# Second-layer weight pieces loaded one behind another, first-layer weights on 128 partitions, diagonals on VectorE, steps re-placed

**Trace summary.** How to read it: one execution, slowest core, us unless ns; L and a number is a source line. 1 busy time by engine, 2 the same in 40 slices (tenths; PEclk the granted TensorE clock), 3 DMA queues, 4 the chain that set the end, 5 groups by cost and what they waited for, 6 DMA issues and landing times.

```text
span 111.7 us, 1936 instructions; the slowest of 8 cores (109.8 to 111.7 us)
## 1 busy us (share of the span) xinstructions
PE 99.5 (89%) x599; PEld 77.5 (69%) x599; DVE 74.1 (66%) x219; ACT 56.6 (51%) x186; POOL 75.5 (68%) x75
## 2 busy tenths in 40 slices
PE   2987917898959779999999999999999999999992
PEld 2766902543737458888688878888888788788991
DVE  3015624978599954699989298499898959970011
ACT  0511007599418771474584869874257767502111
POOL 1776003889888999989999999985966987720000
PEclk9999999999999999999999999999999999999999
DMA  0565799411000114600000217999791000000000
GB/s 8 95 173 138 170 273 327 151 9 18 6 3 12 17 24 141 205 1 4 6 3 3 26 45 185 314 329 307 220 331 40 0 3 0 0 6 0 0 6 0
DMA packets 8895, 10.05 MB, mean 90 GB/s; under 512 B 4322, under 2 KB 7482, under 8 KB 8757
## 3 DMA queue, kind: packets, MB, share of 16 engines
q1 hardware_dynamic: 7809, 9.09, 28.0%
q10 hardware_dynamic: 404, 0.66, 2.3%
q0 software_dynamic: 672, 0.17, 2.1%
HBM read 9.75 MB, written 0.13 MB: 88 GB/s over the span
## 4 chain that ended last, share of the span: by engine, by line
PE 74%; DMA 13%; issue 4%; DVE 4%; ACT 2%; SPq 1%; POOL 0%; DVEq 0%; ACTq 0%
PE strip L925 14%; PE strip L926 13%; PE strip L929 13%; PE acc L885 10%; DMA w_raw<-in_L_rec_f 7%; PE strip L911 6%; DMA found<-in_tables,rows 5%; PE strip L942 4%; PE acc L958 4%; DVE z L578 2%; DMA ids_sb<-in_ids 2%; PE acc L871 2%; DVE scaled L611 2%; PE strip L976 1%; ACT product L735 1%
## 5 line engine op out<-in xcount | busy, mean ns | idle before, releaser
L611 DVE SCALAR_TENSOR_TENSOR scaled<-strip,x_t,scaled 128x128 f32<-128x128 f32 x136 | 37.1, 340 | 2.3 <-PE strip L929 1.4
L473 POOL DMA_INDIRECT found<-in_tables,rows x21 | 23.9, 1137 | 13.0 <-PE strip L911 8.3
L925 PE MATMUL strip<-w_hi,x_hi 128*128 128x512 f32 x70 | 30.5, 436 | 0.0
L735 ACT ACTIVATE product<-strip,x_t 128x128 f32<-128x128 f32 x80 | 22.7, 372 | 12.8 <-PE strip L929 12.6
L489 POOL TENSOR_TENSOR added<-added,product 128x512 f32<-128x512 f32 x20 | 26.2, 1310 | 2.6 <-ACT product L735 1.6
L929 PE MATMUL strip<-w_hi,x_lo 128*128 128x512 f32 x70 | 27.3, 390 | 0.0
L926 PE MATMUL strip<-w_lo,x_hi 128*128 128x512 f32 x70 | 27.2, 388 | 0.0
L925 PEld LDWEIGHTS strip<-w_hi,x_hi 128*128 128x128 f32 x70 | 13.2, 188 | 3.0 <-issue 0.3
L929 PEld LDWEIGHTS strip<-w_hi,x_lo 128*128 128x128 f32 x70 | 13.2, 188 | 2.9
L885 PE MATMUL acc<-z,w 117*128 117x256 f32 (+1 forms) x70 | 14.2, 340 | 1.1 <-DVE z L578 0.6
L926 PEld LDWEIGHTS strip<-w_lo,x_hi 128*128 128x128 f32 x70 | 13.2, 188 | 2.8
(11 more groups left out here) (81 smaller groups left out, 102.1 us busy)
## 6 DMA issues: line engine op xcount, KB each, us to landing
w<-in_L_rec_f SPq DMA_DIRECT2D x1, 2496.0 KB, 13.5
w_raw<-in_L_rec_f SPq DMA_DIRECT2D x4, 512.0 KB, 9.2
shifted<-x_fields SPq DMA_DIRECT2D x6, 273.0 KB
wt<-in_W_top SPq DMA_DIRECT2D x1, 768.0 KB, 14.8
wt<-in_W_top SPq DMA_DIRECT2D x1, 512.0 KB, 15.5
w_raw<-in_L_rec_f SPq DMA_DIRECT2D x1, 448.0 KB, 11.0
found<-in_tables,rows POOLq DMA_INDIRECT x21, 2.9
w<-in_w_upper ACTq DMA_DIRECT2D x1, 234.0 KB
```

The lines of the kernel that those rows point to most:

```text
L473: pool.indirect_dma_start(out=found[:, n, :], out_offset=None, in_=a["tables"][:, :], in_offset=bass.IndirectOffsetOnAxis(ap=rows[:, n:n + ...
L611: dve.scalar_tensor_tensor(into, strip[:, slot_of_strip(q) % Y_BANKS, j, :], x0_t[:, u, f:f + 1], onto, ALU.mult, ALU.add).then_inc(scale_ ...
L735: last = act.activation(into[:, j, :], strip[:, slot_of_strip(q) % Y_BANKS, j, :], ACT.Copy, scale=x0_t[:, u, f:f + 1])
L925: pe.matmul(into, x1_hi[:, columns], hi, start=True, stop=False)
```

**Starting point.**

| | before |
|---|---|
| median of 3 runs | 114.38 us (114.08 to 114.38) |
| the profiled execution's own time | 113.51 us |
| its span, first to last instruction, slowest core | 111.7 us |
| spans of the 8 cores | 109.8 to 111.7 us |
| PE busy | 99.5 us (89%) |
| POOL busy | 75.5 us (68%) |
| DVE busy | 74.1 us (66%) |
| ACT busy | 56.6 us (51%) |
| PE's granted clock, that core | 0.999 |

**Task.**

```python
e = stack([tbl_f[ids[:, f]] for f in range(39)])       # (512, 39, 16)
xk, outs = e, []
for W in (f0, f1, f2):                                 # (39*39, 128), (128*39, 128) twice
    z = einsum('bfd,bgd->bfgd', e, xk).reshape(b, f * g, d)
    xk = einsum('bpd,pm->bmd', z, W)                   # (b, 128, 16)
    outs.append(xk)
h = concatenate([sum(concatenate(outs, 1), -1), dense_ctx], 1)   # (512, 400)
h = relu(h @ W_top1 + b_top1)                          # 512
h = relu(h @ W_top2 + b_top2)                          # 256
y = h @ W_top3
```

**Patch.**

`w0` and its mirror get 128 partitions in place of 117 (the added rows are zeros, the matmuls read the first 117). SP issues `w1` piece 0 as before, waits until the rest of `w0` has landed, issues piece 1, waits until group 1 is gathered, and issues pieces 2 to 4. The diagonals of subs 1 to 7 go from POOL at the start of a sub to DVE at strip 5 of the sub. ACT gets one more strip in sub 5 (and so one more product to add for POOL), and some of its strips change places. Gathers of groups 3 and 4, the low part of the last `w1` piece on POOL, the high and low parts of `w1`, and the plans of groups 1 to 4 change their places. At the start there are two warm-up matmuls fewer, and one more ahead of the strips.

```diff
-BY_ACT = ((0, 2, 3, 5, 7), (0, 2, 4, 6, 7), (0, 2, 5, 7), (0, 2, 4, 6, 7), (0, 2, 3, 5, 7), (0, 1, 3, 6), (0, 2, 5, 7), (0, 1, 4, 7))
+BY_ACT = ((0, 2, 3, 5, 8), (0, 2, 4, 6, 7), (0, 2, 5, 7), (0, 2, 3, 5, 7), (0, 2, 4, 6, 8), (0, 2, 4, 6, 7), (0, 2, 5, 7), (0, 2, 4, 6))
...
-HIGH_W1_AT = {0: 0, 1: 1, 4: 2, 6: 3, 15: 4}
-LOW_W1_AT = {1: 0, 4: 1, 8: 2, 11: 3}
+HIGH_W1_AT = {0: 0, 1: 1, 5: 2, 7: 3, 12: 4}
+LOW_W1_AT = {1: 0, 2: 1, 5: 2, 11: 3}
...
+DIAG_AT = {STRIPS * u + 5: u for u in range(1, SUBS)}
...
-WARM_UP = 18
+WARM_UP = 16
...
-WARM_X1 = 2
+WARM_X1 = 3
...
-GATHERS_IN = {(0, 0): 2, (0, 1): 3, (1, 0): 1, (1, 2): 2, (2, 0): 1, (2, 1): 1}
-W1_BY_POOL_IN = {(1, -1): 0}
+GATHERS_IN = {(0, 0): 2, (0, 1): 5, (1, 1): 1, (2, -1): 2}
+W1_BY_POOL_IN = {(0, 2): 0}
...
-    1: Plan(split=2, thrice=3, tiles=(3, 5), products=(4, 6), x0_t=7, kept=7, layer0=(8, 8), x1=8),
-    2: Plan(split=8, thrice=10, tiles=(13, 15, 16, 18), products=(13, 15, 17, 18), x0_t=10, kept=10, layer0=(18, 18, 19, 19), x1=19),
-    3: Plan(split=18, thrice=None, tiles=(), products=(21, 26, 29, 34), x0_t=22, kept=23, layer0=(27, 35, 35, 37), x1=38),
-    4: Plan(split=43, thrice=None, tiles=(), products=(47, 49, 51, 54), x0_t=48, kept=48, layer0=(53, 54, 56, 56), x1=58),
+    1: Plan(split=3, thrice=4, tiles=(4, 5), products=(4, 6), x0_t=7, kept=7, layer0=(8, 8), x1=8),
+    2: Plan(split=8, thrice=10, tiles=(11, 15, 17, 18), products=(12, 15, 17, 18), x0_t=10, kept=10, layer0=(19, 19, 19, 19), x1=19),
+    3: Plan(split=20, thrice=None, tiles=(), products=(20, 22, 30, 33), x0_t=23, kept=25, layer0=(27, 36, 36, 38), x1=38),
+    4: Plan(split=36, thrice=None, tiles=(), products=(44, 48, 51, 53), x0_t=41, kept=43, layer0=(48, 53, 54, 58), x1=58),
...
-        w0 = sb("w0", [ROWS, T0, MAPS])
-        w0_mirror = sb("w0_mirror", [ROWS, T0, MAPS])
+        w0 = sb("w0", [P, T0, MAPS])
+        w0_mirror = sb("w0_mirror", [P, T0, MAPS])
...
-            for i in range(W1_PIECES):
+            load_w1(0)
+            sp.wait_ge(w0_rest_in, 32)
+            load_w1(1)
+            wait_gathered(sp, 1)
+            for i in range(2, W1_PIECES):
                 load_w1(i)
...
-            pool.wait_ge(mask_in, 16)
             later = GATHERS_BEHIND
             for u in range(SUBS):
-                if u:
-                    pool.wait_ge(x0_t_ready, group_of(u) + 1)
-
-                    at_least(pool, sums_done, u - DIAG_SLOTS + 1)
-                    diagonal(pool, u).then_inc(diag_ready, 1)
...
+                if q in DIAG_AT:
+                    u = DIAG_AT[q]
+                    dve.wait_ge(x0_t_ready, group_of(u) + 1)
+
+                    at_least(dve, sums_done, u - DIAG_SLOTS + 1)
+                    diagonal(dve, u).then_inc(diag_ready, 1)
...
-                    last = pe.matmul(acc0[:, 0:size], w0[:, t, :], z0[:, m % Z_SLOTS, size * k:size * k + size],
+                    last = pe.matmul(acc0[:, 0:size], w0[0:ROWS, t, :], z0[:, m % Z_SLOTS, size * k:size * k + size],
...
-        laid = np.zeros((*of_rows.shape, MAPS), w0_rows.dtype)
-        laid[of_rows >= 0] = w0_rows[of_rows[of_rows >= 0]]
+        laid = np.zeros((P, T0, MAPS), w0_rows.dtype)
+        laid[0:ROWS][of_rows >= 0] = w0_rows[of_rows[of_rows >= 0]]
```

**After the run.** The edit cost 3.4% of the run time.

The changed kernel is slower: the ratio of its time to that of before is 1.034, with a 95% interval of 1.029 to 1.039. Three of its six executions took 117.80, 117.89 and 117.95 us, four of the six of the kernel before 113.83 to 114.38 us, some 3.7 us less; the ratios in this document leave out executions in which some cores ran slower at a lower clock than the rest, as in the other three of the changed kernel (127.22 to 128.78 us, median of all six 122.59 us). The two others of the kernel before took 115.33 and 116.06 us. The profiled execution took 127.22 us, with cores 0 and 1 at a clock of 0.825, so it is read on core 2, whose span of 115.4 us is like those of the 117.8 us executions (up to 116.2 us).

A forecast was written before the change was run, and what follows sets the result against it. PE was taken to bound the kernel from 45 us on, so the gain lay ahead: 2.3 us from an earlier start plus 0.2 us from diagonals and re-placed steps, 2.5 us, 114.4 to 111.9 us, range 110.5 to 113.4.

The forecast's parts named there:

- the price of the diagonals: Subs 1 to 7: diagonals put 3.4 us on DVE; with the re-placed steps counted as 0.2 us of gain.
- the re-placed steps: The change's other moved work, counted together with the diagonals' move to DVE as 0.2 us of gain.
- The gain at the start: Ahead of the strips: later weight pieces held back, strips start near 14.9 us in place of 17.25 us, 2.3 us.
- the start of 14.9 us that was forecast: First strip: the first second-layer weight piece lands near 14.9 us, PE is ready at 14.7 us.
- The 5.1 us taken off GpSimd: Seven diagonals at 0.72 us leave POOL, which gives a strip to ACT; part of the 0.2 us gain.
- The path to a slower time: Middle strips: late pieces 2 to 4 stall them 2.5 us, diagonals on DVE stall too: 115.2 us; slower 0.07.
- DVE's diagonals stall a strip per sub: Second half of the slower path: diagonals on DVE hold up one strip in each sub; whole path 115.2 us.
- the sum: Whole forecast gain: 2.3 us at the start plus 0.2 us from diagonals and re-placed steps, 2.5 us.

The follow-up runs named there:

- the 1.88 us case: Changed kernel with GpSimd's low part of the last weight piece moved back to the start of sub 1; one execution, 117.61 us.

**Why the prediction was wrong.**

The forecast was 111.9 us, 2.5 us faster; measured were 117.8 to 118.0 us, slower by 3.4% (interval 2.9 to 3.9%).

**The main cause is one instruction, the diagonal of sub 1, on VectorE.** VectorE multiplies two operands that both lie in SBUF, and it stood still while GpSimd ran three operations in a row: 5.09 us in place of 0.48 us on core 2 (3.8 to 5.1 us on six of the eight cores, 2.7 and 1.6 us on the others). A product of the first layer stands behind it in VectorE's order, so PE (TensorE) waited 4.7 us, and behind the wait its granted clock was 0.50 for another 4.4 us. With that instruction alone moved two strips earlier, ahead of GpSimd's run, it took 0.48 us on every core and the clocks were 0.985 to 1.000; the best of four executions took 113.3 us in place of 117.8 us, and the middle of the eight cores' spans was 110.9 to 111.7 us in all four, in place of 114.9 to 115.4 us. With all seven diagonals back on GpSimd the kernel took 112.5 us.

**The step that failed** was the price of the diagonals: "7 x 0.48 = 3.4 us on DVE", counted with the re-placed steps as 0.2 us of gain. The 0.48 us was read at 14.4 us, where GpSimd was idle (it stood 8.28 us until 18.6 us), and was carried to places where GpSimd is busy 13.90 of 15 us. The trace of the kernel before already held the warning. On its slowest core the low part of x0, also a VectorE operation on two SBUF operands, took 1.78 us beside a GpSimd add, while the same form takes 0.42 us elsewhere:

```profile
30.44 1.78 DVE L559 TENSOR_TENSOR x_parts<-x,x_parts 39x256 fp32r<-39x256 f32 x1
30.65 1.27 POOL L489 TENSOR_TENSOR added<-added,product 128x512 f32<-128x512 f32 x1
```

VectorE's scaling operations, whose main operand lies in PSUM, kept their 0.34 us throughout. The Trainium skill states the rule in "SBUF — State Buffer", section "Who interferes with whom": a VectorE instruction with two SBUF inputs contends with a GpSimd instruction that reads SBUF, and the loser blocks. The traces here agree, with 0.48 us alone against 5.09 us beside GpSimd's operations. They add that a VectorE instruction can lose to several GpSimd operations one behind another.

**The gain at the start was too large and was read from one core.** The forecast counted 2.3 us from PE's wait of 2.92 us for the first weight piece. That wait was the slowest core's (core 5); on cores 0 to 3 it was 0 to 0.9 us, and those cores started their first strip at 15.1 to 16.0 us against 17.2 us. The loads changed alone bring every core to 14.4 to 15.4 us in the profiled execution and the kernel gains 0.7 us, by a ratio of 0.994 (interval 0.990 to 0.999). The mechanism fits: with the later pieces held back (and 128 partitions for the first-layer weights, which the run changed with them) the first piece lands earlier, and the start of 14.9 us that was forecast is close. The worth was a third of it, as the time is that of the slowest of eight cores, and the others stood close behind: the core that had waited 2.9 us became 2.4 us shorter (111.7 to 109.3 us between the profiled executions), one that had not waited no shorter (109.8 and 109.9 us).

**The 5.1 us taken off GpSimd were worth nothing that a run shows.** Its busy time did fall, from about 75 to 72 us, with one more product to add (1.3 us). PE was idle 0 to 1.1 us from 50 to 100 us with either kernel, and with the diagonals back on GpSimd the kernel is 0.9 us faster than with all seven on VectorE and the first in a free place.

**The path to a slower time** that the forecast named, at 115.2 us, was that weight pieces held back arrive late and that "DVE's diagonals stall a strip per sub". Only the second half came near, and not as a stall in each sub but as one in sub 1, since the other six diagonals took at most 1.76 us and PE had work. The held-back pieces 2 to 4 did no such harm: PE's only wait for weights in the changed kernel was for the first piece, at most 1.1 us.

**The granted clock was not in the sum.** On core 2 PE had 0.99 us of work in the 5.7 us from 36.3 us, and the clock fell from 1.00 to 0.50, the 1.2 GHz level, until about 46.6 us; in the 4.4 us behind the wait PE did 2.2 us of work. With the hole filled by 18 matmuls whose results are not used, the clock stayed at 1.00 in that stretch and the kernel took 116.0 us at best in place of 117.8 us; the middle of the cores' spans was 1.1 us less. So the idle time itself is the larger part of the loss. The Trainium skill's "TensorE: Matmul & The Clock Gate", Part 1, names the two levels and says that the default state is throttled and that activity releases it; the windows here agree, with 0.50 behind the idle time, 1.00 again behind some 4.6 us of work without a break, and 1.00 on all eight cores from 36 to 50 us where the hole was filled.

What stays open: why all other parts of the change, without the diagonals on VectorE, are worth only 1 to 1.9 us was not taken apart further. A wait of 1.2 to 1.8 us of PE for another first-layer product stayed in every run that keeps the new places. It stands behind a low part of weights on VectorE that took 1.6 to 2.6 us beside a GpSimd add, 1.22 us elsewhere. On core 2 of the changed kernel:

```profile
23.54 2.62 DVE L536 TENSOR_TENSOR w_lo<-w_raw,w_hi 128x1024 fp32r<-128x1024 f32 x1
23.79 1.27 POOL L494 TENSOR_TENSOR added<-added,product 128x512 f32<-128x512 f32 x1
26.81 0.29 PE L821 MATMUL acc<-select_sb,x_parts 103*128 103x40 f32 x1 [1.83 <-DVE z L577]
```

This is a likely part of the rest; it was only read, not tested.

**What to carry to other kernels.**

Before moving an operation to VectorE, look at where its operands lie and what GpSimd does at that place. With two operands in SBUF its price can be not its own duration but the length of GpSimd's unbroken run (5.09 us in place of 0.48 us here), so put it where GpSimd waits, or read one operand from PSUM. (Beside a gather it kept its length here, but the gather was late.) In an engine that works in order, ask next who stands behind the moved instruction. And read a wait that is to be won on all cores, as the time is that of the slowest core: a wait of 2.9 us on one core was worth 0.7 us here.

**What the runs showed of the hardware.**

- A VectorE `tensor_tensor` on two SBUF operands does not get in between GpSimd operations that follow each other without a gap: it took 5.09 us behind three of them (1.30, 2.08 and 1.26 us), 1.88 us where the first gap came after one, and 1.25 us where it met the rest of one. Gaps of 0.08 to 0.09 us, where a GpSimd operation waits for the one before it, were enough, and it ended 0.35 to 0.37 us behind the start of the gap each time.
- By the profile's starts VectorE's operation had begun first in the longest cases (36.26 us against 36.47 us of GpSimd's add in the changed kernel, 35.88 against 36.11 us in the 1.88 us case, 30.44 against 30.65 us before), and it was still the one that was held. A start 0.2 us earlier in the record does not say who waits.
- The other way round, VectorE's operation holds GpSimd's gathers. Alone a gather takes 0.94 us. On the slowest core before, VectorE's low part of a weight piece ran from 27.37 to 28.59 us; the gather that began at 27.41 us took 2.01 us, so it ended 0.83 us after VectorE did. Those begun at 18.62 and 21.74 us took 1.64 and 1.77 us beside the same operation and ended 0.83 and 0.81 us after it. VectorE's low part kept its 1.22 us each time.
- VectorE's scaling operations with their main operand in PSUM took 0.33 to 0.35 us each before and after, whatever GpSimd did beside them.
- The same idle time did not always cost the clock at once: before, the slowest core stood 2.9 us ahead of 17.2 us at a clock of 1.00 throughout, while core 4 of the same run, after 2.3 us of the same wait, was granted 0.50 from about 17.0 to 20.3 us, though it had been at work again since 16.28 us. In the changed kernel the 4.7 us of idle time brought the half clock before their end on core 2, and on core 4 only behind it.
